# Self-attention in a decoder layer: the value products of two key tiles in one burst

**Profile.** How to read it: one execution, slowest core, us unless ns; L and a number is a source line. 1 busy time by engine, 2 the same in 40 slices (tenths; PEclk the granted TensorE clock), 3 DMA queues, 4 the chain that set the end, 5 groups by cost and what they waited for, 6 DMA issues and landing times. The chain is left out here.

```text
span 1487.2 us, 24352 instructions
## 1 busy us (share of the span) xinstructions
PE 1200.7 (81%) x9298; PEld 593.2 (40%) x9298; DVE 1018.5 (68%) x2051; ACT 718.7 (48%) x1463; POOL 525.8 (35%) x273
## 2 busy tenths in 40 slices
PE   6777899898898769789899989999998993384534
PEld 3422333333332456344444444444444431272223
DVE  6689788788784275677575756566665611986978
ACT  3146677777777621124444443444434452325752
POOL 8000000000000030046667675666676795510004
PEclk9879999999999977799999999999999997597967
DMA  3700020020000230520404040312213003510001
GB/s 103 183 22 1 2 46 2 2 47 2 2 1 1 100 143 29 147 47 14 121 13 122 13 112 23 88 48 67 55 57 78 13 23 86 201 46 1 1 0 57
DMA packets 36378, 78.86 MB, mean 53 GB/s; under 512 B 6241, under 2 KB 16514, under 8 KB 35878
## 3 DMA queue, kind: packets, MB, share of 16 engines
q1 hardware_dynamic: 36070, 77.03, 18.8%
q0 software_dynamic: 192, 0.27, 0.2%
HBM read 49.09 MB, written 28.18 MB: 52 GB/s over the span
## 5 line engine op out<-in xcount | busy, mean ns | idle before, releaser
L1111 POOL TENSOR_TENSOR total<-total,xprobs 128x1410 f32<-128x1410 f32 (+12 forms) x160 | 397.4, 2484 | 242.4 <-ACT xprobs L1159 237.9
L1159 ACT ACTIVATE xprobs<-psum 128x193 f32<-128x193 f32 (+5 forms) x560 | 222.7, 428 | 343.5 <-PE psum L1313 191.7
L494 ACT ACTIVATE probs<-psum 128x512 f32<-128x512 f32 (+3 forms) x640 | 296.7, 537 | 147.9 <-PE psum L610 83.0
L513 DVE TENSOR_REDUCE mx<-psum 128x2 f32<-128x1024 f32 (+3 forms) x320 | 323.9, 1060 | 55.3 <-PE psum L556 31.2
L1199 DVE CUSTOM_DVE_ANT_0 xjunk<-psum,contraction_rows 128x512 f16<-128x512 f32 (+3 forms) x448 | 239.5, 584 | 90.9 <-PE psum L1263 53.8
L1290 PE MATMUL psum<-xprobs,v_st 128*64 128x193 f32 (+5 forms) x1120 | 184.0, 444 | 7.6 <-ACT xprobs L1159 7.2
L605 PE MATMUL psum<-contraction_rows 64*128 64x512 f16 (+3 forms) x640 | 171.2, 355 | 17.0 <-ACT probs L494 13.0
L1258 PE MATMUL psum<-KHL,QHH 128*128 128x512 f16 (+3 forms) x448 | 147.4, 349 | 27.6 <-DMA KM<-xdense_qk 17.2
L1308 PE MATMUL psum<-QHH,KHL 128*128 128x193 f16 (+5 forms) x560 | 166.2, 303 | 2.9 <-ACT xprobs L1159 2.4
L556 PE MATMUL psum<-contraction_rows 64*128 64x512 f16 (+3 forms) x640 | 144.5, 364 | 27.7 <-DVE mx L513 24.2
L1309 PE MATMUL psum<-contraction_rows,KM 128*128 128x193 f16 (+5 forms) x560 | 165.1, 299 | 0.0
(11 more groups left out here) (184 smaller groups left out, 1714.9 us busy)
## 6 DMA issues: line engine op xcount, KB each, us to landing
xdense_qk<-xdense SPq DMA_DIRECT2D x32, 400.2 KB, 4.3
QHH<-xdense_qk SPq DMA_DIRECT2D x16, 400.2 KB, 7.0
KHL<-xdense_qk SPq DMA_DIRECT2D x16, 400.2 KB, 7.1
contraction_rows<-dense_qk SPq DMA_DIRECT2D x48, 128.0 KB
at<-att_x SPq DMA_DIRECT2D x3, 2048.0 KB, 9.3
att_x<-att SPq DMA_DIRECT2D x8, 448.0 KB, 2.5
contraction_rows<-xdense_qk SPq DMA_DIRECT2D x8, 400.2 KB, 10.2
KM<-xdense_qk SPq DMA_DIRECT2D x8, 400.2 KB, 11.5
```

The costliest lines, as they stand in the source:

```text
L494: nc.scalar.activation(probs[:, i % SETS, j, q0:], s_ps(n)[:, q0:], ACT.Exp, scale=1.0 / SELF_ONE).then_inc(exp_done, 1)
L513: nc.vector.tensor_reduce(mx[c][:, j:j + 2, t, i], pair(n)[:, :, 0:keys], AX, ALU.max).then_inc(aux_used, 1)
L1111: nc.gpsimd.tensor_tensor(total[0:rows, c, :, q0:n], total[0:rows, c, :, q0:n], probs[0:rows, i % SETS, :, q0:n], ALU.add).then_inc(sum_do ...
L1159: nc.scalar.activation(probs[0:rows, i % SETS, h, lo:hi], s_ps(n)[0:rows, 0:hi - lo], ACT.Exp, scale=1.0 / XONE).then_inc(exp_done, 1)
```

**Timings so far.**

- time, median of 3 runs: 1485.94 us (1484.86 to 1501.21)
- profiled execution, own time: 1489.36 us
- its span: 1487.2 us
- mean granted TensorE clock over the span: 0.915
- busy: TensorE matmul: 1200.7 us (81%)
- busy: VectorE: 1018.5 us (68%)
- busy: ScalarE: 718.7 us (48%)
- busy: GpSimd: 525.8 us (35%)

**Reference program.**

```python
q, k, v = heads(x @ Wq + bq), heads(x @ Wk + bk), heads(x @ Wv + bv)
scores = jnp.einsum('bhqd,bhkd->bhqk', q, k) * (1.0 / np.sqrt(hd)) + bias[None]
attn = jax.nn.softmax(scores, axis=-1)
out = jnp.einsum('bhqk,bhkd->bhqd', attn, v)
```

**Patch.** The value products are issued for two sets at a time, at every even set: those of sets i - 2 and i - 1 behind the third score tile of set i, and those of the last two sets at the end. `probs` gets four buffers in place of three. It is no allocation of its own any more and lies in the second half of `contraction_rows`.

```diff
@@ attend_self @@
-    SRING, RING, SETS = 3, 2, 3
+    SRING, RING, SETS = 3, 2, 4
...
-        probs = sb("probs", [P, SETS, GH, CH], F32)
+        probs = m.spare.rearrange("p (s j q) -> p s j q", s=SETS, j=GH)
@@ attend_self, the order of TensorE @@
                     for x in after[key]:
                         last_half = fill(*x, last_half)
                     i = set_of[key[:3]]
-                    if j == 2 and i:
+                    if j == 2 and i and i % 2 == 0:
+                        weigh(*sets[i - 2])
                         weigh(*sets[i - 1])
                         last_half = None
+                weigh(*sets[-2])
                 weigh(*sets[-1])
@@ build @@
             m.Q4, m.K4 = (late[:, i * rows_self:(i + 1) * rows_self].rearrange("p (a j s) -> p a j s", a=2, j=GH // 2)
                           for i in range(2))
+            m.spare = late[:, 2 * rows_self:].bitcast(F32)
```

**Predicted.** It took a ring of TensorE scores and ScalarE probabilities with three score banks, no single engine, to bound the loop. Losses of 9 and 7 us made 1486 + 16, say 1500 us, 8 times in 10 between 1478 and 1522.

**Outcome.** Change in run time: +1.5%.

The changed kernel took 1511.76 us (median of 4 runs, 1508.78 to 1516.39) against 1489.3 us (4 runs of before, beside it): a ratio of 1.0147, 95% interval 1.0105 to 1.0188. Its profiled execution has a span of 1510.6 us and a mean granted clock of 0.905.

What follows compares the result with a forecast made beforehand.

Steps and rivals of the forecast that it cites:

- The burst's length: Self-attention loop, TensorE: a set of 512 columns holds it 0.99 us, the two-set burst about 1.85 us.
- ScalarE runs dry: Self-attention loop: 2.75 us to the next score against 1.56 us of work, so ScalarE idles about 1.2 us once.
- How many pairs lose how much: Self-attention loop: some 60 pairs lose about 0.15 us each, 9 us; some 15 near the end about 0.5, 7 us.
- case of a larger loss: Loop: VectorE also runs dry per burst, waits add up to 0.45 us per pair, 1522 us; over 2% slower: 0.21.
- 0.62 us of idle time per set before: Loop before, one steady set: ScalarE idles 0.62 us, then works 2.07 us on four tiles; a set takes about 2.6.
- The saving: Self-attention loop, TensorE: 80 fewer bursts, about 0.14 us fixed each, save at most 11 us if all on the path.
- if TensorE kept all that the dropped burst starts give: Strongest way to a gain: busiest TensorE fills both rings ahead of the burst, keeps most of 11 us, giving 1476 us.
- Buffers: Self-attention loop: the probabilities' fourth buffer and new place cost nothing, since the old three never held ScalarE back.
- the stages behind: Stages after the self-attention loop: taken to be the same, with no change in time.

**Why the prediction was right, and what it left out.**

The time forecast was 1500 us with a range of 1478 to 1522; 1511.8 us was measured, slower by 1.5% where 0.9% was forecast (14 of 1486 us). The direction and the mechanism that it priced were right, and the sum of what it priced nearly so (16 us, 17.4 measured in the self-attention loop); a second one of about 13 us was not in the sum, and some 9 us came back in stages that it took for unchanged.

**The main cause.** The order on TensorE: the value products of two sets (a pair) in one burst, instead of one, make the self-attention loop 31.0 us longer (409.9 to 440.9 us in the profiled executions). With the new buffers and the old order the loop takes 410.8 us, and the kernel 0.9974 of the time before. The loop's loss has two parts. About 17 us are the longer stretches in which TensorE hands out no tiles, with ScalarE and VectorE running dry: with the clock kept nearly full by extra matmuls, whose results nobody reads, in TensorE's waits, the paired order takes 427.9 us and the single order 410.5. The other 13 us are TensorE's clock, which falls to its half level in the paired order and not, or hardly, in the single one (440.9 to 427.9 us when the added work holds it up). These are loops of single profiled executions; the medians of the paired kernel with and without the added work, 1506.6 and 1511.8 us, differ by 5.1 us, so the size of the clock's part is less sure than that there is one.

**The burst's length: right.** The prediction took two sets of 512 columns to hold TensorE for 1.85 us, twice 0.99 less a fixed 0.14. Two bursts at full clock held it for 1.86 and 1.85 us (496.16 to 498.02 and, with the clock held, 496.05 to 497.90).

**ScalarE runs dry: right.** It said that three banks hold 1.56 us of exponentials, less than a burst and the tiles around it, and that ScalarE would idle 1.2 us once per pair. In the last chunk it idled 1.18 us at full clock, and 1.38 us in the run with the extra matmuls; in the middle of the loop, with the extra matmuls, mostly 1.0 to 2.2 us once per pair (335 to 424 us). In the last chunk, where no maxima are left, a pair went from 4.78 to 5.42 us: 0.64 us where about 0.5 was predicted. Before, ScalarE idled 0.33 us per set there.

**How many pairs lose how much: too small in the middle.** The prediction gave 9 us to the pairs between whose score tiles TensorE also makes tiles for the maxima, and 7 us to about 15 pairs near the end (1502 us in sum, put at 1500). At full clock the last chunk (512 queries, 16 sets) loses 2.9 us (39.6 against 36.7), since it has only eight pairs, six of them of full width, and the rest of the loop 14.5 us, of which 7.5 us in the first group. There two half-clock stretches were left, so the division in the first group is open. VectorE is part of the middle's loss. In the three groups behind the first, up to the last chunk, the pairs cost 7.1 us at full clock, and TensorE's waits for VectorE ahead of the score tiles for the maxima rose by 5.0 us; waits of TensorE with the extra matmuls, first in the single order (203 to 471 us), then in the paired one (211.5 to 487 us):

```profile
PE psum L556 <- DVE mx L513: 7.2, 20, 0.5
...
PE psum L556 <- DVE mx L513: 12.2, 28, 0.5
```

The prediction had VectorE only in its case of a larger loss. Its 0.62 us of idle time per set before was read from one set (which by the same reading takes 2.7 us, not 2.6); between 325 and 409 us most of ScalarE's waits were 0.3 to 1.4 us. How much of the 14.5 us comes from the products' being one set later, rather than from their coming two at a time, was not separated.

**The clock: the step that was missing.** The prediction's sum took TensorE at the pace of the kernel before, whose PEclk was 1.00, and asked only how its work is ordered. In the changed kernel PEclk is 0.97 to 0.98 in the middle of the loop and 0.75 to 0.83 in the last chunk. The sequence there repeats: 1.9 us burst, then eight score tiles in 3.6 us, in which TensorE waits for ScalarE ahead of five of them (0.47 us at the first, then one tile per exponential of 0.5 us, where tiles that wait for nothing start 0.23 us apart), then the next burst at half clock, 3.3 us. The pair takes 6.83 us in place of 5.42. In the single order TensorE has one such wait of 0.47 us per 2.39 us and the clock stays full. That it is the idleness and not the bursts that brings the clock down is shown by the run in which two extra matmuls stand in each of these waits: the bursts are the same, PEclk is 1.00, the pair takes 5.41 us. The same kind of extra work in the waits of the kernel with single bursts changes nothing (its loop takes 410.5 us against 409.9). In the middle of the loop, from 170 us to the last chunk, the four falls come at the wait for the last maxima of a chunk, and with four extra matmuls in that wait they are gone (not each such wait brings one: none came at the wait of 1.61 us that ends at 280.2 us). One of them begins at 443.0 us, where a burst of 3.29 us left ScalarE idle for 2.82 us:

```profile
442.24 0.22 PE L569 MATMUL psum<-c,shift 128*16 128x128 f16 x1 [1.64 <-DVE shift L520]
...
443.62 3.29 PE L587 MATMUL psum<-contraction_rows,v_stage 128*32 128x512 f32 x16
...
447.27 4.03 ACT L494 ACTIVATE contraction_rows<-psum 128x512 f32<-128x512 f32 x8 [2.82 <-PE psum L605]
```

A page of the Trainium skill, "TensorE: Matmul & The Clock Gate", describes under "A second HAM failure mode: psum-queue depth-cycling" a kernel in which TensorE idles briefly and often between groups of matmuls and its clock swings between the two levels. The traces agree: in the last chunk no wait ahead of a tile is longer than 0.47 us, and the bursts take 1.92 and 3.3 us.

**The saving: real, and off the path.** The forecast allowed 11 us if TensorE kept all that the dropped burst starts give. The 0.14 us per pair is there in the full bursts (1.86 us in place of twice 0.99), but it did not shorten the loop: in the last chunk TensorE waits for ScalarE, in the middle also for VectorE.

**Buffers: right.** The fourth buffer and its place were expected to cost nothing, and with them alone the kernel took 1485.1 us against 1488.0. In the last chunk the lateness costs nothing either: with mostly single bursts, one set later, a set there takes 2.39 us as before as soon as the clock is full. That kernel still lost 0.69% (loop 422.6 us), with half-clock stretches near the chunks' starts; what the double bursts kept there and the lateness bring was not separated.

**Why the total stayed in the range.** The loop lost 31 us, and the median grew by 22. The prediction took the stages behind for unchanged; the profiled execution was 9 us shorter there, 7 of them in the cross-attention (602.4 to 595.3 us), which the change does not touch. Over the eight kernels profiled for this study that stage is the shorter the less of it runs at half clock (595 us with 10 us at half clock, 601 to 602 us with 24 to 31 us), so the clock is the likely reason; why it fell less often there after the change is open. Without those 9 us the median would have been near 1520 (1489.3 + 31), just inside the range. Its upper end, 1522, was reckoned from VectorE running dry, not from the clock: that it had room for the clock's 13 us is luck.

**What to carry to other kernels.**

A burst on an in-order engine is priced by what its consumers have in their rings when it starts: here 1.56 us of exponentials against a burst of 1.85 us plus the tiles around it, and in the last chunk the pair's loss came out at 0.64 us where 0.5 was computed. When work is grouped more coarsely, look at TensorE's waits between the groups as well as at the groups, and read PEclk in windows of the loop and not as a mean of the span: 0.915 against 0.905 hides a loop that went from 1.00 to 0.83 in its last chunk. A run that fills waits with useless work tells a fall of the clock from a longer path, but only beside a control that shows that the filling itself is free.

**What the runs showed of the hardware that was not expected.**

In the last chunk of the changed kernel the clock fell to its half level with no wait longer than 0.47 us: between two bursts five score tiles in a row waited, the first 0.47 us, the others so that they started 0.49 us apart in place of 0.23. The state repeated: with the burst at half clock, ScalarE idled 2.80 us in place of 1.18, and the pairs from 501.58 us on took 6.82 to 6.83 us each as long as the full sets lasted. That the slow burst brings on the next one is not shown. Extra matmuls, about 0.2 us each, made the stage faster although TensorE was 86% busy there (25.83 of 30 us), the last chunk by 7.2 us (46.8 to 39.6). The single order came back by itself: in the kernel with late single bursts three bursts of 1.94 us at half clock were followed by bursts of 1.07 us.
